# One graph layer on one core: a looped group pipeline rewritten as a straight-line pipeline with fewer stages

### Which function is being tuned?

```python
h = jnp.maximum(_layernorm(x, axis=-1), 0.0)
x_col = h[dst]                                   # edge_index = (src, dst)
feat = jnp.concatenate([x_col, h[src] - x_col], axis=-1)
hid = jax.nn.relu(feat @ W1 + b1)                # W1 is 256 x 128
messages = hid @ W2 + b2
out = jax.ops.segment_max(messages, dst, num_segments=6250)
out = jnp.where(jnp.isneginf(out), 0, out)
return x + out
```

### What does the change do?

The edge stage is written out without loops, with every wait on a constant. The P window and Q rows are now summed in one PSUM accumulation (an f32 one-hot matmul of 64 rows, then four f32 matmuls of the gathered rows with the identity), so that ScalarE's relu with b1 reads PSUM directly, and the sum on VectorE and one evacuation are gone. Edge rows (relative destination, penalty) are loaded by DMA to all partitions in place of a broadcast by two bf16 matmuls. The scan reads the messages from PSUM, b2 is added behind the selection, and the selection matmul gives 64 node rows, which are added to a window of x and stored to `out` group by group, after a DRAM copy of x to `out`. PSUM banks come in pairs, and the gather has 14 buffers; groups are shifted so that the partial one is the first. The table stage is also unrolled, has 50 tiles of 125 nodes, and lays nodes out so that each partition holds neighbouring rows.

```diff
+    RING = 14
+    AHEAD = 8
+            def load_row(g):
+                sp.dma_start(rowbuf[:, c, :, :].rearrange("p a e -> p (a e)"),
+                             bass.AP(rows_dram.tensor, g * 2 * GE, [[0, P], [1, 2 * GE]])).then_inc(row_in[c], 16)
...
+            def store_window(g):
+                sp.wait_ge(S_["res_done"], g + 1)
+                wait(sp, "out_stored", 16 * g)
+                sp.dma_start(out[bass.ds(base, WN), :], res[:, g % RS, :]).then_inc(S_["out_stored"], 16)
...
+            def gather(g, signal):
+                c = g % RING
+                wait(pool, "gi_done", g - RING + 1)
+                for t in tiles_in(g):
+                    j = g * GT + t
                     pool.indirect_dma_start(G[:, c, t, :], None, q_table[:, :],
-                                            bass.IndirectOffsetOnAxis(ap=idx[:, c, t:t + 1], axis=0)).then_inc(signal, 16)
+                                            bass.IndirectOffsetOnAxis(ap=idx_all[:, j // MT, j % MT:j % MT + 1], axis=0)
+                                            ).then_inc(signal, 16)
...
+            def broadcast_p(g):
+                pe.matmul(A_ps[g % 2][:, :], p_win[:, g % AHEAD, :], onehot[:, g % 2, :], start=True, stop=False
+                          ).then_inc(S_["px_done"], 1)
+            def add_q(g):
+                pe.wait_ge(gathered[g % RING], 16 * tiles_before(g + RING, RING))
+                for t in tiles_in(g):
+                    i = pe.matmul(A_ps[g % 2][:, t * P:(t + 1) * P], G[:, g % RING, t, :], ident[:, :], start=False, stop=(t == GT - 1))
...
+            for s in range(NG + 1):
+                if s < NG:
+                    add_q(s)
+                if s >= 1:
+                    turn(s - 1)
+                if s + 1 < NG:
+                    broadcast_p(s + 1)
+                if s < NG:
+                    messages(s)
+                if s >= 1:
+                    select(s - 1)
...
+            def one_hot(g):
+                dve.wait_ge(row_in[g % AHEAD], 16 * (g // AHEAD + 1))
+                dve.tensor_scalar(onehot[:, g % 2, :], rowbuf[0:WN, g % AHEAD, 0, :], iota_part[0:WN, 0:1], None,
                                   ALU.is_equal).then_inc(S_["onehot_done"], 1)
...
+                dve.tensor_tensor_scan(S[:, k, :], rowbuf[:, g % AHEAD, 1, :], M_ps[k][:, :], initial, ALU.add, ALU.max
...
+            for s in range(NG + 1):
+                if s < NG:
+                    select_columns(s)
+                    scan(s)
+                if s >= 1:
+                    finish(s - 1)
+                if s + 2 < NG:
+                    one_hot(s + 2)
```

More of the change, by code:

```diff
@@ L40, in gnn_kernel @@
     GE = 512
-    WN = 64
[L42 to L51, removed]
+    GT = GE // P
+    NG = -(-E // GE)
+    NJ = -(-E // P)
+    FRONT = (NG * GT - NJ) * P
+    FIRST_T = FRONT // P
+    GR = 2
+    RE = GR * GE
+    R = -(-(E + FRONT) // RE)
+    MT = RE // P
+    E_TAIL = E + FRONT - (R - 1) * RE
+    WN = 64
+    NP = 125
+    NT = N // NP
     BT = 4
     NB = -(-NT // BT)
[L54 to L57, removed]
+    NA = 112
+    assert NP * NT == N and NG == R * GR and 0 < FRONT < GE and RE - GE < E_TAIL < RE and 96 < R <= P
+    X_CUTS = [0, 1, 3, 6, 10, NB]
     NO_NODE = N
@@ L109, in gnn_kernel @@
[L109 to L112, removed]
+        b2_rows = sb("b2_rows", [P, F], f32)
+        x_sb = sb("x_sb", [NP, NT, F], f32)
+        stats = sb("stats", [NP, 2, BT, 6], f32)
+        mean_var = sb("mean_var", [NP, 2, BT, 2], f32)
+        std = sb("std", [NP, 2, BT], f32)
+        rstd = sb("rstd", [NP, 2, BT], f32)
+        h_sb = sb("h_sb", [NP, 2, BT, F], f32)
@@ L114, in gnn_kernel @@
+        hT_sb = sb("hT_sb", [P, NT, NP], f32)
+        q_rows = sb("q_rows", [NP, QS, BT * F], f32)
+        p_rows = sb("p_rows", [NP, 2, BT * F], f32)
         src_row = sb("src_row", [R, RE], i32)
         src_row_f = sb("src_row_f", [R, RE], f32)
[L116 to L125, removed]
+        dst_x = sb("dst_x", [R, RE + 2], i32)
+        base_f = sb("base_f", [R, GR], f32)
+        end_f = sb("end_f", [R, GR], f32)
+        wide = sb("wide", [R, GR], f32)
+        near_end = sb("near_end", [R, 1], i32)
+        near_end_f = sb("near_end_f", [R, 1], f32)
+        reaches = sb("reaches", [R, GR], f32)
@@ L126, in gnn_kernel @@
+        base_w = sb("base_w", [R, GR], f32)
+        change = sb("change", [R, RE + 1], f32)
+        rowpack = sb("rowpack", [R, GR, 2, GE], bf16)
+        rel_last = sb("rel_last", [R, RE], f32)
         base_row = sb("base_row", [1, NG], i32)
+        base_c = sb("base_c", [1, NG], i32)
         end_row = sb("end_row", [1, NG], i32)
-        wide_row = sb("wide_row", [1, NG], f32)
+        wide_row = sb("wide_row", [1, NG + 1], f32)
         any_wide_i = sb("any_wide_i", [1, 1], i32)
-        block_end = sb("block_end", [1, EARLY], f32)
@@ L131, in gnn_kernel @@
[L131 to L143, removed]
+        idx_all = sb("idx_all", [P, R, MT], i32)
@@ new lines, in gnn_kernel, with wait @@
+        gathered = [sem(f"gathered{c}") for c in range(RING)]
+        win_in = [sem(f"win_in{c}") for c in range(AHEAD)]
+        row_in = [sem(f"row_in{c}") for c in range(AHEAD)]
+        xw_in = [sem(f"xw_in{c}") for c in range(AHEAD)]
+        q_stored = [sem(f"q_stored{c}") for c in range(QS)]
+        p_stored = [sem(f"p_stored{c}") for c in range(2)]
+        def wait(eng, name, value):
+            if value > 0:
+                eng.wait_ge(S_[name] if isinstance(name, str) else name, value)
@@ L200, in p_table_stored, with tiles_in, tiles_before, uses @@
+        def tiles_of(b):
+            return min(BT, NT - b * BT)
+        def tiles_in(g):
+            return range(FIRST_T if g == 0 else 0, GT)
+        def tiles_before(g, slots=1):
+            return sum(len(tiles_in(k)) for k in range(g % slots, g, slots))
+        def uses(slots, c, n):
+            return (n - c + slots - 1) // slots
+        def q_table_stored(eng):
+            for c in range(QS):
+                eng.wait_ge(q_stored[c], 32 * uses(QS, c, NB))
         def p_table_stored(eng):
-            for c in range(P_SLOTS):
-                eng.wait_ge(S_[f"p_stored{c}"], 16 * ((NB - 1) // P_SLOTS + (1 if c == 0 else 0)))
+            for c in range(2):
+                eng.wait_ge(p_stored[c], 32 * uses(2, c, NB))
@@ L233, in _ @@
-            sp.dma_start(next_flat[R - 1:R, 0:E_TAIL - 1],
-                         dst[E_FULL + 1:E].rearrange("(r e) -> r e", r=1)).then_inc(S_["dstn_in"], 16)
+                t0, t1 = X_CUTS[k] * BT, min(X_CUTS[k + 1] * BT, NT)
+                sp.dma_start(x_sb[0:NA, t0:t1, :], x_nodes[0:NA, t0:t1, :]).then_inc(S_[f"x_in{k}"], 16)
+                sp.dma_start(x_sb[NA:NP, t0:t1, :], x_nodes[NA:NP, t0:t1, :]).then_inc(S_[f"x_in{k}"], 16)
+            for k in range(5):
+                load_x(k)
@@ L243, in _ @@
-            sp.wait_ge(S_["pool_init"], 1)
-            sp.dma_start(p_table[N:N_FULL + P, :], zeros[0:P - N_TAIL, :]).then_inc(S_["p_zero"], 16)
-            sp.dma_start(p_table[N_FULL + P:NPAD, :], zeros[:, :]).then_inc(S_["p_zero"], 16)
[L247 to L254, removed]
-                        sp.dma_start(table[bass.ds(b * (BT * P), BT * P), :].rearrange("(t p) f -> p t f", p=P),
-                                     rows_sb[:, c, :, :]).then_inc(S_[f"{name}_stored{c}"], 16)
@@ L322, in _ @@
[L322 to L326 removed]
+                sp.dma_start(b1_col[:, :], b1.rearrange("(k a) -> k a", a=1)).then_inc(S_["bias_in"], 16)
+                sp.dma_start(base_row[:, 1:NG], bass.AP(dst.tensor, GE - FRONT, [[GE * NG, 1], [GE, NG - 1]])).then_inc(S_["base_in"], 16)
@@ new lines, in _ @@
+                sp.dma_start(end_row[:, 0:NG - 1], bass.AP(dst.tensor, GE - FRONT - 1, [[GE * NG, 1], [GE, NG - 1]])).then_inc(S_["base_in"], 16)
+                sp.dma_start(near_end[:, :], bass.AP(dst.tensor, (NG - 2) * GE - FRONT, [[0, R], [1, 1]])).then_inc(S_["dst_in"], 16)
+            sp.dma_start(b2_rows[:, :], bass.AP(b2.tensor, 0, [[0, P], [1, F]])).then_inc(S_["bias_in"], 16)
+            q_nodes = q_table.rearrange("(p t) f -> p t f", t=NT)
+            for b in range(NB):
+                n, c = tiles_of(b), b % QS
+                sp.wait_ge(S_["q_evac"], b + 1)
+                rows = q_rows[:, c, 0:n * F].rearrange("p (t f) -> p t f", f=F)
+                sp.dma_start(q_nodes[0:NA, b * BT:b * BT + n, :], rows[0:NA]).then_inc(q_stored[c], 16)
+                sp.dma_start(q_nodes[NA:NP, b * BT:b * BT + n, :], rows[NA:NP]).then_inc(q_stored[c], 16)
@@ new lines, in _ @@
+            sp.wait_ge(S_["rows_ready"], 2)
+            sp.dma_start(rows_dram[:, :], rowpack[:, :, :, :].rearrange("r u a e -> r (u a e)")).then_inc(S_["rows_stored"], 16)
+            p_nodes = p_table[0:N, :].rearrange("(p t) f -> p t f", t=NT)
+            for b in range(NB):
+                n, c = tiles_of(b), b % 2
+                sp.wait_ge(S_["p_evac"], b + 1)
```

(215 more changed lines are left out.)

749 lines of the change are left out of this document (194 added, 555 removed).

### Where does the old version spend its time?

The page is one execution under the profiler, slowest core; times in us unless marked ns, Lnnn a source line. Parts: engine busy times, 40 slices in busy tenths (PEclk is TensorE's granted clock), DMA queues, the critical chain, the costliest instruction groups (busy, mean ns, idle before and its releaser), DMA issues.

```text
span 1352.2 us, 21890 instructions
## 1 busy us (share of the span) xinstructions
PE 983.6 (73%) x4551; PEld 641.7 (47%) x4636; DVE 710.6 (53%) x1749; ACT 538.4 (40%) x1079; POOL 761.6 (56%) x818
## 2 busy tenths in 40 slices
PE   3757777777687877676678777778767767676777
PEld 3625445444454544444445454445444545454445
DVE  5535455554554545454555555455545555464556
ACT  5624344333333434333333343433443334343344
POOL 4565555555566556555556555556656565565650
PEclk8968788877888888888888889778888898888888
DMA  7611111111111111111111111111112122211220
GB/s 170 188 51 46 46 44 46 44 47 48 43 47 48 46 45 48 42 47 46 45 45 48 48 44 47 44 44 48 46 45 56 51 56 59 54 53 51 62 54 19
DMA packets 66864, 73.05 MB, mean 54 GB/s; under 512 B 17397, under 2 KB 53427, under 8 KB 66650
## 3 DMA queue, kind: packets, MB, share of 16 engines
q0 software_dynamic: 25024, 51.30, 14.5%
q1 hardware_dynamic: 41819, 21.52, 5.9%
HBM read 62.67 MB, written 10.08 MB: 54 GB/s over the span
## 4 chain that ended last, share of the span: by engine, by line
PE 34%; another core or an unknown queue 33%; issue 13%; ACT 9%; DVE 4%; DMA 4%; SPq 1%; DVEq 1%; ACTq 1%
PE bank L724 10%; PE bank L714 7%; PE bank L742 5%; PE bank L734 4%; ACT H L573 4%; PE bank L705 4%; DMA rowbuf<-rows_dram 3%; ACT px_sb L577 2%; PE bank L727 2%; DVE px_sb L918 1%; DVE S L938 1%; ACT idx L542 1%; ACT M L581 1%; PE bank L689 1%
## 5 line engine op out<-in xcount | busy, mean ns | idle before, releaser
L376 POOL DMA_INDIRECT G<-q_table,idx x782 | 738.3, 944 | 537.1 <-issue 241.0
L724 PE MATMUL bank<-H,w_sb 128*128 128x512 f32 x392 | 253.7, 735 | 210.8 <-ACT H L573 143.9
L577 ACT ACTIVATE px_sb<-bank,b_col 128x512 f32<-128x512 f32 x196 | 134.3, 685 | 407.5 <-remote 239.4
L918 DVE TENSOR_TENSOR px_sb<-bank,px_sb 128x512 f32<-128x512 f32 x196 | 135.6, 692 | 257.6 <-ACT px_sb L577 230.5
L938 DVE TENSOR_TENSOR_SCAN S<-bank,S,M 128x512 f32<-128x512 f32 x195 | 249.3, 1279 | 38.8 <-issue 23.5
L742 PE MATMUL bank<-L,ST 128*128 128x64 f32 x1568 | 225.8, 293 | 46.7 <-DVE outT L944 44.3
L742 PEld LDWEIGHTS bank<-L,ST 128*128 128x128 f32 x1568 | 219.7, 216 | 53.3 <-issue 31.2
L714 PE MATMUL bank<-onehot,p_win 128*128 128x512 f32 x392 | 236.3, 688 | 11.2 <-issue 11.0
L724 PEld LDWEIGHTS bank<-H,w_sb 128*128 128x128 f32 x392 | 84.1, 229 | 299.3 <-issue 192.8
L586 ACT ACTIVATE ST<-bank 128x512 f32<-128x512 f32 x196 | 117.0, 597 | 239.7 <-remote 213.5
L944 DVE TENSOR_TENSOR outT<-outT,bank 128x64 f32 x196 | 41.4, 211 | 301.8 <-remote 269.4
(11 more groups left out here) (76 smaller groups left out, 326.2 us busy)
## 6 DMA issues: line engine op xcount, KB each, us to landing
G<-q_table,idx POOLq DMA_INDIRECT x782
p_win<-p_table SPq DMA_DIRECT2D x196, 32.0 KB
rowbuf<-rows_dram SPq DMA_DIRECT2D x196, 2.0 KB
q_table<-q_rows SPq DMA_DIRECT2D x12, 256.0 KB, 2.6
p_table<-ST SPq DMA_DIRECT2D x12, 256.0 KB
out_dram<-x_sb SPq DMA_DIRECT2D x12, 256.0 KB
x_sb<-in_x_dram SPq DMA_DIRECT2D x2, 512.0 KB, 6.1
x_sb<-in_x_dram SPq DMA_DIRECT2D x1, 768.0 KB, 9.6
```

The costliest lines, as they stand in the source:

```text
L376: pool.indirect_dma_start(G[:, c, t, :], None, q_table[:, :], bass.IndirectOffsetOnAxis(ap=idx[:, c, t:t + 1], axis=0)).then_inc(signal, 16)
L577: act.activation(px_sb[:, lo % 2, :], PX_ps[:, :], ACT.Identity, bias=b1_col[:, :]).then_inc(S_["px_evac"], 1)
L724: pe.matmul(M_ps[:, :], w2_sb[:, :], H[:, (lo - 1) % 2, :], start=True, stop=True).then_inc(S_["m_done"], 1)
L918: dve.tensor_tensor(px_sb[:, lo % 2, :], GT_ps[:, :], px_sb[:, lo % 2, :], ALU.add).then_inc(S_["sum_done"], 1)
```

### What were the times without the change?

| what | value |
|---|---|
| time, median of 3 | 1055.16 us |
| span of the profiled execution (its own time is not listed) | 1352.2 us |
| TensorE, matmul busy | 983.6 us, 73% |
| GpSimd busy | 761.6 us, 56% |
| VectorE busy | 710.6 us, 53% |
| ScalarE busy | 538.4 us, 40% |
| mean granted TensorE clock | 0.854 |
| DMA | 73.05 MB, 54 GB/s |
| chain that ended last | PE 34%, unknown releaser 33%, issue 13% |

### What happened to the run time?

The changed kernel takes 6159.49 us (6154.68 to 6163.17, four runs) against 1055.15 us before; the ratio is 5.84, 95% interval 5.828 to 5.845. The forecast of 1041 us, range 1018 to 1086, is missed by a factor of about six.

A forecast was written before the change was run, and what follows sets the result against it. The prediction took GpSimd's issue of gathers as the bound, 782 x 1.245 = 974 us. With 55 us before the first gather and a 12 us tail it summed to 1041 us, range 1018 to 1086.

The forecast's parts named there:

- The change keeps all 782 gathers, so the 974 us stay. It moves only the ends.: Edge stage: 782 gathers at 1.245 us each still need 974 us; only the start and the tail change.
- the terms of the sum: Whole kernel: 55 us to the first gather, 974 us of gathers, 12 us of tail, together 1041 us.
- the way named for a slower end: Edge stage: cross-engine loop or lower-clocked TensorE sets 5.2 us a group, giving 1086 us; chance of slower 0.24.
- The bound by GpSimd's issue: Edge stage: GpSimd issues gathers 1.245 us apart, 4.98 us per group, 974 us for 782.
- The ends: Before and after the gathers: start about 5 us earlier, tail about 12 us instead of 22.
- the 5 us of an earlier start: Table stage: unrolling and larger descriptors should let the gathers begin about 5 us earlier, an estimate.
- The tail: After the gathers: shrinks to one group's chain and a 64-row store, about 12 us instead of 22.
- TensorE fits under the gathers: Edge stage: TensorE's new work per group, 4.65 us, just fits under the gathers' 4.98 us.
- the forecast's sum of 4.65: TensorE per group: P and message matmuls 1.02 us each, transposes 0.60, selection 1.00, adding Q about 1.0.
- The loop across engines: Edge stage: P matmul, messages, scan, finish, one-hot and handshakes take about 4.9 us a group, just fitting under 4.98.

### Why was the prediction wrong?

**The main cause.** The changed kernel takes 6159 us because a flag for the whole kernel, set when any group's window can't be used, sends GpSimd into its serial branch for all 196 groups, 30.5 us each instead of about 5 in the plain branch, which has gathers alone. With the test for windows near the last node moved by one group and the last two groups reading back what was stored, so that these inputs don't set the flag, the kernel took 1100 us (called the plain-branch run from here on): 5059 of the 5104 us lost went away. With the flag then set by force, though every group's window could be used, it took 6163 us again; and the kernel before with its flag forced took 5731 us. Of the 30.5 us of a group, GpSimd works 16.9, since the branch adds a second gather, scatters, index loads and an addition, and waits 9.7 for DMAs to land.

**The step that failed: "The change keeps all 782 gathers, so the 974 us stay. It moves only the ends."** The forecast costed the plain branch, and never asked which branch these inputs take. The change stores 64-row windows straight to `out`, clips them at node 6186, and so adds a test on the first node of the group before the last. That group begins 928 edges before the end, which at 16 edges a node is about 58 nodes, so it starts among the last 64; its first edge goes to node 6191. The diff and the inputs would have shown it. None of the terms of the sum, nor the way named for a slower end (a loop across engines, or TensorE at a lower granted clock, at 5.2 us a group, 1086 us), had anything to do with it.

**The bound by GpSimd's issue was right for the plain branch, its term too small.** The forecast added 55 us to the first gather, 974 us for 782 gathers and their issue, and 12 us behind them. In the plain-branch run the chain that ended last was 70% gathers and 22% their issue, and the issue kept 0.31 us between two. But gathers that were to take 1.245 us with their issue take 1.31 us there, from the first start at 56.4 us to the last end at 1083.5 us, 1027 us in place of 974. That is 5.25 us a group, close to the 5.2 of the way named for a slower end, but from another cause; the nearness is chance. Whether the same bound held in the timed runs of the kernel before, as the forecast took it, wasn't tried.

**What stretched them is one operation of VectorE, a rival that the forecast hadn't.** With the selection columns written by four operations with one tile operand each, in place of one on two SBUF tiles, the gathers' mean fell from 1.009 to 0.954 us and the time from 1100 to 1060 us, while doubling the row loads' 51 MB left the mean at 1.004 us. In the plain-branch run the 195 gathers that the operation overlapped took 1.201 us in the mean, and the other 587 took 0.945. Why it holds a gather up is not shown. A path into SBUF that both want would fit its length inside a gather (0.41 us), which is about what that gather gains (1.39 against 0.94). The Trainium skill's page "SBUF — State Buffer", section "Who interferes with whom", says that a VectorE instruction with two inputs in SBUF contends with a GpSimd instruction that reads SBUF. The gathers read their indices there, and this trace agrees in part: the selection operation brings a gather to 1.39 us, but another operation with two inputs in SBUF, the addition of x to a window (64 partitions, 0.28 us), left the 93 gathers around it at 0.945 us. In the same place the Trainium skill's page reports a probe in which `tensor_tensor` did not stall DMA; for these gathers, which have indices to read, the measurement differs.

**The ends were too hopeful.** The first gather starts at 56.4 us in the plain-branch run and at 56.5 us in the kernel before, so the 5 us of an earlier start didn't come (the 59.5 us of the forecast was the first start in a window that began at 60 us). The tail is 15.5 us (1099.0 - 1083.5), not 12: the last window waits for the store before it and then reads x back, and VectorE waits 5.3 us for that.

**That TensorE fits under the gathers was right.** In the plain-branch run its work for a group repeats after 4.66 us where gathers are there, as the forecast's sum of 4.65 had it: products with the identity, transposes, P matmul, messages and selection start 1.00, 0.53, 1.05, 1.05 and 1.03 us apart (their durations in the rows below are longer, as neighbours overlap). The loop across engines, forecast at 4.9 us, isn't the limit either, as VectorE has under 2% of the chain. With the two-tile operation replaced, TensorE has 49% of the chain and GpSimd 30%, so the two are about level, and the whole new pipeline comes out at 1060 us, 0.45% above the kernel before. The sum has then 55.2 us to the first gather, 984 us of gathers and 15.5 us behind them, in place of 55, 974 and 12. Why it ends 4 us above the kernel before wasn't tried. In none of its forms was the new pipeline faster than the kernel before, to which the forecast gave a chance of 0.70. TensorE's part of the timeline of the plain-branch run, in which the distance from 704.85 to 709.51 is to be seen (start, duration, operation, idle time before it):

```profile
704.85 1.16 PE L525 MATMUL bank<-ident,G 128*128 128x128 f32 x8 [1.24 <-DMA G<-q_table,idx_all]
...
705.85 0.60 PE L537 MATMUL bank<-ident,S 128*128 128x128 f32 x4
...
706.38 1.12 PE L519 MATMUL bank<-onehot,p_win 64*128 64x512 f32 x2
...
707.43 1.12 PE L531 MATMUL bank<-H,w_sb 128*128 128x512 f32 x2
...
708.48 1.10 PE L545 MATMUL bank<-ST,L 128*64 128x129 f32 x8
...
709.51 1.16 PE L525 MATMUL bank<-ident,G 128*128 128x128 f32 x8
```

### What carries over to other kernels?

Before costing a change, find every branch whose condition depends on data, and work out which side these inputs take; a flag for the whole kernel makes one group's exception everybody's price. In a profile after, compare the count of each instruction line with the count that the plan has: 2,984 instructions on GpSimd for 782 gathers named the cause in one line. And where GpSimd's DMA issue is the bound, look at what VectorE runs beside it: here one operation of 0.41 us a group, on two SBUF tiles, cost 41 us, though VectorE was only half busy.

### What did the runs show of the hardware?

A gather with 128 indices takes GpSimd 0.944 us in the median; in the serial branch one that also adds to its destination takes 1.557 in the mean and a scatter 1.015; each has about 0.30 us before the next. A VectorE operation of 0.41 us on two SBUF tiles of 128 partitions makes a gather around it up to 0.45 us longer; one of 0.28 us with two SBUF operands of 64 partitions leaves it as it was. Four of 0.24 us with one tile operand and a scalar per partition leave the gathers' median at 0.944, with 36 of 252 overlapped ones over 1.0. In the serial branch TensorE waited 23 us a group for gathered rows (4508 us over 196 groups) and was granted a mean clock of 0.57 from 130 us on, mostly the lower of its two levels, 1.2 GHz; in the plain branch, from 140 to 1084 us, it was busy 95% of the time and was granted 0.97, mostly 2.4 GHz. In the serial branch that has no part in the end, as TensorE isn't on the chain.
